# Expert attention over picked (query, expert) pairs in 11 tiles of 128, in place of all queries for all experts

## The chip, the cores and the metric

The kernel runs on the 8 cores of one Trainium2 chip, each core with its own half of one of four batch entries, without any exchange between them. The metric is the device time of the slowest core in microseconds (us). A core has a matmul engine (TensorE, PE; its weight loads are listed as PEld), VectorE (DVE), ScalarE (ACT), GpSimd (POOL), and SyncE (SP), which issues the DMAs. The engines run their own instruction lists in order and wait for one another by semaphores.

## The reference, cut to what matters

Two layers of cross attention and feed-forward on x of (4, 512, 256). The change lies in the feed-forward of the first layer, a mixture of 8 attention experts with a router that keeps two per query (scores, softmax and values run over all 512 keys of the batch entry, 16 heads of width 16):

```
chances = softmax(router(x));  top-2 experts per query, gates = their chances / their sum, others 0
for e in range(8):
    q, k, v = x @ qW[e].T + qb[e],  x @ kW[e].T + kb[e],  x @ vW[e].T + vb[e]
    y[e] = softmax(q k^T / 4) v @ oW[e].T + ob[e]
out = sum over e of gates[:, e] * y[e]
```

An expert's result counts for a query only where its gate is not zero, so of 256 x 8 = 2048 (query, expert) pairs of a core 512 count. Scores need high accuracy (their maximum is taken off exactly), so q and k are each split into three bf16 parts, laid as 96 rows, and the K and V projections are done in three fp32r products (high and low parts).

## The kernel before, in words

The stages follow each other: prepare, first attention, experts, second attention, the feed-forward with sign weights. `expert_stage` computes all 256 own queries for each expert. Per expert there are 16 steps (`STEPS`). A step has three parts: `maxima` (scores of 128 queries on partitions, two heads, 512 keys, line 1194), of which DVE takes the row maximum (line 1422); `attend` (scores again, transposed, four heads of 256 queries and 128 keys, line 1209, with three more rows that take the maximum off), of which ACT takes the exponential (line 1342); and `values` (exponentials times values and ones, four heads at a time in four column groups, line 1224). The maxima reach the query rows by way of `max_split` (four small DVE operations, lines 1432 to 1435), `row_max` (a turn by PE, line 1235), a copy by ACT (line 1396) and a DMA `move_max`.

The order of all engines comes from one list, `ALL_STEPS`. `PLAN` and `AFTER` say what stands in which of the 16 slots of a round; each engine walks the list and runs its own part of every step, so an engine's order is fixed, and a wait holds up all that is behind it on that engine. `maxima` and `attend` take turns on three pairs of PSUM banks, bank 6 holds the sums of `values`, and bank 7 (`SH`) is shared by the projections, `row_max` and the output product (`add`), one after the other (`MISC_LIST`).

`project` (line 1257) and `project_v` (line 1271) make q, k and v of a later expert; ACT copies them out (lines 1376, 1379, 1390), POOL splits them (`split_parts`, lines 1040 to 1043), and SP moves them to the 96 rows of `qs` and `ks` (`move_split`, line 1082, six DMAs each). `evacuate` and `move_out` (lines 1095, 1096) bring the sums to `nd`, `norm` (line 1443) divides, `add` (line 1307) multiplies by the output weights, and `added_up` (line 1461) adds the result, times the gate, to x. The router's steps are spread over the first rounds (`PLACED`), as only `added_up` needs them. `keep_busy` (line 117) issues matmuls whose result is not used.

## Time and profile before

| what | value |
|---|---|
| runs of the kernel | 431.58, 434.24, 434.5 us; median 434.24 |
| span of the profiled execution, slowest core (3) | 432.2 us; all cores 426.7 to 432.2 |
| busy, share of the span | PE 394.2 us (91%), DVE 308.2 (71%), ACT 247.1 (57%), POOL 183.3 (42%) |
| weight loads | 250.8 us (58%) |
| DMA | 38.10 MB, mean 88 GB/s |

The profiled execution's own time is not listed apart from its span; the span is 2.0 us under the median of the three runs, which hold what lies around it too. The span runs from the first to the last instruction of a core. The granted clock of TensorE is the share of 2.4 GHz: 1.00 is 2.4, 0.50 is 1.2 GHz.

### The profile page before, as it was taken

Reading aid. Unit: us, or ns where it says so; the run is one execution under the profiler, and the core shown is the slowest. Engines: PE = TensorE matmul, PEld = TensorE weight load, DVE = VectorE, ACT = ScalarE, POOL = GpSimd, SP = SyncE. Lnnn points to the kernel's source line nnn. Section 1 sums busy time; section 2 is a strip of 40 time slices with the busy share of each in tenths; the row PEclk is TensorE's granted clock in tenths of the full one; section 3 lists DMA queues with packets and bytes.
Section 4 is the critical chain, followed back from the end, with each engine's and each line's share of the span. In section 5 each row is a group of like instructions: output and inputs, shape, how many; then the busy total and the mean of one; then the engine's idle time right before and its main releaser. Section 6 shows DMA issues by size and latency. Waiting matters only on the chain. (4 is left out here: it accounts for less than half of the span.)

```text
span 432.2 us, 8005 instructions; the slowest of 8 cores (426.7 to 432.2 us)
## 1 busy us (share of the span) xinstructions
PE 394.2 (91%) x3130; PEld 250.8 (58%) x3130; DVE 308.2 (71%) x426; ACT 247.1 (57%) x366; POOL 183.3 (42%) x175
## 2 busy tenths in 40 slices
PE   2978895969999999999999999999999989998997
PEld 2627684747444545455455445545534535988897
DVE  3479773595889888869878777877888793564414
ACT  1314641226776776777777678577576586145422
POOL 0059230752723375377458349429222221030235
PEclk9999999597999999999999999999999999999999
DMA  6770008607127226422621711702610400000000
GB/s 146 188 260 16 2 9 216 186 17 216 38 70 198 82 65 163 121 85 87 186 80 36 204 51 55 192 19 83 169 42 14 143 19 26 14 2 2 2 0 26
DMA packets 27247, 38.10 MB, mean 88 GB/s; under 512 B 4337, under 2 KB 16969, under 8 KB 27081
## 3 DMA queue, kind: packets, MB, share of 16 engines
q1 hardware_dynamic: 27209, 37.58, 30.6%
q8 instruction: 25, 0.41, 0.4%
q14 instruction: 13, 0.11, 0.1%
HBM read 13.90 MB, written 0.26 MB: 33 GB/s over the span
## 5 line engine op out<-in xcount | busy, mean ns | idle before, releaser
L1422 DVE TENSOR_REDUCE experts_nmx<-ps 128x2 f32<-128x1024 f32 x128 | 154.0, 1219 | 38.7 <-PE ps L1194 37.7
L1342 ACT ACTIVATE experts_prob<-ps 128x1024 f32<-128x1024 f32 x128 | 131.2, 1026 | 51.3 <-PE ps L1209 50.0
L1224 PE MATMUL ps<-experts_prob,experts_vs 128*32 128x256 f32 x1024 | 81.8, 391 | 1.0 <-ACT experts_out_sb L1402 0.8
L1209 PE MATMUL ps<-experts_qs,experts_ks 99*128 99x256 bf16 x512 | 78.5, 276 | 1.1 <-DVE experts_nmx L1422 1.1
L1194 PE MATMUL ps<-experts_ks,experts_qs 96*128 96x512 bf16 x256 | 79.3, 394 | 0.0
L1209 PEld LDWEIGHTS ps<-experts_qs,experts_ks 99*128 99x128 bf16 x512 | 40.0, 98 | 56.7 <-issue 40.1
L1224 PEld LDWEIGHTS ps<-experts_prob,experts_vs 128*32 128x32 f32 x1024 | 20.2, 107 | 52.5 <-issue 44.5
L117 PE MATMUL ps<-main_const 128*128 128x128 f32 x366 | 49.5, 286 | 1.2 <-PEq L955 0.6
L117 PEld LDWEIGHTS ps<-main_const 128*128 128x128 f32 x366 | 47.0, 201 | 4.2 <-issue 3.1
L1443 DVE RECIPROCAL experts_nd<-experts_nd 128x256 f32<-128x256 f32 x16 | 27.9, 1742 | 2.4 <-DMA experts_nd<-experts_out_sb 2.4
L1040 POOL TENSOR_TENSOR experts_parts_q<-experts_raw_q,experts_parts_q 128x512 bf16<-128x512 f32 x7 | 8.2, 1168 | 45.1 <-ACT experts_raw_q L1376 45.1
L1194 PEld LDWEIGHTS ps<-experts_ks,experts_qs 96*128 96x128 bf16 x256 | 21.3, 101 | 8.9 <-ACT experts_prob L1342 2.9
L1048 POOL TENSOR_TENSOR experts_nd<-experts_nd 128x256 f32<-128x256 f32 x14 | 10.5, 749 | 37.0 <-DVE experts_nd L1443 37.0
L1257 PE MATMUL ps<-expert_weights_xh,expert_weights_w_high 128*128 128x256 f32 (+1 forms) x64 | 18.9, 377 | 6.2 <-ACT experts_raw_q L1376 5.9
L926 POOL TENSOR_TENSOR expert_weights_w_low<-expert_weights_w_raw,expert_weights_w_high 128x1024 fp32r<-128x1024 f32 x8 | 19.8, 2479 | 10.6 <-ACT expert_weights_w_high L920 10.6
L1745 POOL TENSOR_TENSOR sign_hp<-sign_hf,sign_hp 128x256 fp32r<-128x256 f32 x16 | 12.1, 774 | 26.4 <-DVE sign_hp L1735 26.4
L1056 POOL TENSOR_SCALAR experts_nd<-experts_nd,expert_weights_vb 128x256 f32<-128x256 f32 x14 | 13.2, 945 | 22.6 <-PE ps L1307 21.4
L1271 PE MATMUL ps<-expert_weights_wv_high,expert_weights_xh 128*128 128x256 f32 x64 | 20.2, 316 | 0.0
L1040 POOL TENSOR_TENSOR experts_parts_k<-experts_raw_k,experts_parts_k 128x512 bf16<-128x512 f32 x14 | 16.3, 1163 | 7.3 <-ACT experts_raw_k L1379 7.3
L1402 ACT COPY experts_out_sb<-ps 128x256 f32<-128x256 f32 x32 | 11.9, 372 | 12.8 <-PE ps L1224 12.8
L1271 PE MATMUL ps<-expert_weights_wv_low,expert_weights_xh 128*128 128x256 f32 x64 | 18.6, 290 | 0.0
L1271 PE MATMUL ps<-expert_weights_wv_high,expert_weights_xl 128*128 128x256 f32 x64 | 18.5, 289 | 0.0
(248 smaller groups left out, 644.8 us busy)
## 6 DMA issues: line engine op xcount, KB each, us to landing
experts_ks<-experts_parts_k SPq DMA_DIRECT2D x48, 256.0 KB, 4.3
experts_qs<-experts_parts_q SPq DMA_DIRECT2D x48, 128.0 KB, 2.3
expert_weights_w_raw<-in_e_qk SPq DMA_DIRECT2D x8, 512.0 KB, 4.1
experts_nd<-experts_out_sb SPq DMA_DIRECT2D x64, 64.0 KB, 1.9
expert_weights_wv<-in_e_v SPq DMA_DIRECT2D x8, 256.0 KB, 2.8
expert_weights_wo<-in_e_o SPq DMA_DIRECT2D x8, 256.0 KB, 5.1
signs_k<-in_k SPq DMA_DIRECT2D x1, 1024.0 KB, 7.3
expert_weights_w_raw<-in_a SPq DMA_DIRECT2D x2, 512.0 KB, 4.6
```

Of the source, the lines that this page charges most:

```text
L117: nc.tensor.matmul(t.ps[:, bank, 0:P], t.ident, t.ident, start=True, stop=True)
L926: nc.gpsimd.tensor_tensor(self.w_low[m % 2][:], self.w_raw[m % 2][:], self.w_high[m % 2][:].bitcast(F32), ALU.subtract)\
L1040: does.tensor_tensor(mid, raw, high, ALU.subtract)
L1056: biased = does.tensor_scalar(whole, whole, vb[:, m, c:c + 1], None, ALU.add)
L1194: last = nc.tensor.matmul(pair_of("maxima", m, a)[:, j, :], qs[m % QK_DEEP][0:SPLIT_ROWS, 2 * pair + j, q * P:(q + 1) * P], ks[m % QK_DEEP ...
L1209: last = nc.tensor.matmul(pair_of("attend", m, a)[:, j, p * SQ:(p + 1) * SQ], ks[m % QK_DEEP][:, G4 * g + h, k * P:(k + 1) * P], qs[m % QK ...
L1224: last = nc.tensor.matmul(OUT[32 * j:32 * (j + 1), :], vs[m % 2][:, k, G4 * g + j, :, :].rearrange("p d a -> p (d a)"), prob[:, k, j, :], ...
L1257: last = nc.tensor.matmul(out, w[:, col:col + P], x[:, kc, 0:n], start=part == 0 and kc == 0, stop=part == 2 and kc == KC - 1)
L1271: last = nc.tensor.matmul(SH[:, tile * D:(tile + 1) * D], x[:, kc, tok:tok + P], w[:, kc * D:(kc + 1) * D], start=kc == 0 and part == 0, s ...
L1342: nc.scalar.activation(prob[:, k, :, :].rearrange("p (j h) n -> p j (h n)", j=2), pair_of("attend", m, a), ACT.Exp, scale=DH ** -0.5).then ...
L1422: nc.vector.tensor_reduce(nmx[:, q, 2 * pair:2 * pair + 2], pair_of("maxima", m, a), AX.X, ALU.max, negate=True)\
L1443: nc.vector.reciprocal(nd[c][:, 1, :], nd[c][:, 1, :]).then_inc(inverse, 1)
```

## The change

The router runs first. A pair (query, picked expert) gets a place in its expert's list by a matmul of the 0/1 mask with a triangular matrix (`ranks`). The pairs are laid in 11 tiles of 128: tiles 0 to 7 hold the first 128 pairs of each expert, tiles 8 to 10 the pairs beyond 128 of up to three experts, which DVE finds (`picks`). For a tile, `select` makes a 0/1 matrix, `gather` multiplies the normalised queries by it, `project_q` makes q of the tile (plain fp32), `output` and `scatter` (a second 0/1 matrix, `slots`) bring the result back to the 256 queries, where `added_up` adds it. K and V are made once for each of the 8 experts, as before, and are saved to DRAM (`save_k`, `save_v`); tiles 8 to 10 fetch K, V and the q and output weights of their expert with indirect DMAs of POOL (`gather_k`, `gather_v`, `load_q`, `load_o`). A tile has 8 steps: `attend` has eight heads of 128 queries, `values` eight heads in two halves, `maxima` two heads as before. In a slot PE issues `attend` of the next step, then `maxima`, then `values` of the step before. The K and V projections now take turns with `maxima` and `attend` on the three bank pairs. The core of the diff (`+` new, `-` gone; empty lines are dropped):

```diff
+TOP, T = 2, P
+EXTRA = (SQ * TOP - E) // T
+M = E + EXTRA
...
+def round_plan(n):
+    plan = {s: [] for s in range(STEPS)}
+    for s in range(STEPS):
+        for kind, at in ("attend", s + 1), ("maxima", s), ("values", s - 1):
+            tile, a = n + (kind == "maxima") + at // STEPS, at % STEPS
+            plan[s].append((kind, tile, a))
+            if kind == "values" and a % TK == TK - 1:
+                plan[s] += [("evacuate", tile, a // TK), ("move_out", tile, a // TK)]
+    plan[0] += [("row_max", n, 1), ("max_taken", n, 1), ("move_max", n, 1), ("project", n + 2, 0), ("project_taken", n + 2, 0),
+                ("split_k", n + 2, 0), ("select", n + 2)]
+    plan[1] += [("project", n + 2, 1), ("project_taken", n + 2, 1), ("split_k", n + 2, 1), ("gather", n + 2), ("gathered", n + 2), ("gather_v", n + 1)]
+    plan[2] += [("project_q", n + 2), ("q_taken", n + 2), ("split_q", n + 2), ("norm", n - 1, 1), ("gather_k", n + 2)]
+    plan[3] += [("project_v", n + 1, 0), ("max_split", n + 1, 0), ("move_k", n + 2)]
+    plan[4] += [("project_v", n + 1, 1), ("values_taken", n + 1), ("row_max", n + 1, 0), ("max_taken", n + 1, 0),
+                ("move_max", n + 1, 0), ("output", n - 1), ("output_taken", n - 1), ("move_q", n + 2), ("save_v", n + 1)]
+    plan[5] += [("split_w", n + 3), ("scatter", n - 1), ("added_up", n - 1), ("save_k", n + 2)]
+    plan[6] += [("load_kv", n + 5), ("load_q", n + 4), ("load_o", n + 1)]
+    plan[7] += [("max_split", n + 1, 1), ("norm", n, 0)]
+    return [step for s in range(STEPS) for step in plan[s]]
...
+STATIC = ("project", "project_taken", "split_k", "move_k", "save_k", "project_v", "values_taken", "save_v", "split_w", "load_kv")
+LATE = ("gather_k", "gather_v")
...
+START = [("load_kv", 2), ("load_kv", 3), ("route_hidden", 0), ("project", 0, 0), ("project_taken", 0, 0), ("split_k", 0, 0), ("route_norm", 0),
+         ("route_turn", 0), ("project", 0, 1), ("project_taken", 0, 1), ("split_k", 0, 1), ("route_logits", 0),
+         ("route", 0, 0), ("route", 0, 1),
+         ("project_v", 0, 0), ("project_v", 0, 1), ("values_taken", 0), ("save_v", 0)]
+START += [("route", 0, i) for i in range(2, ROUTE_STEPS)]
+START += [("split_w", 2), ("move_k", 0), ("project", 1, 0), ("project_taken", 1, 0), ("split_k", 1, 0),
+          ("project", 1, 1), ("project_taken", 1, 1), ("split_k", 1, 1),
+          ("ranks", 0), ("select", 0), ("gather", 0), ("gathered", 0), ("project_q", 0), ("q_taken", 0), ("split_q", 0), ("move_q", 0), ("load_q", 2),
+          ("project_v", 1, 0), ("project_v", 1, 1), ("values_taken", 1), ("save_k", 0), ("split_w", 3),
+          ("gates_made", 0), ("move_k", 1), ("save_v", 1), ("save_k", 1)]
+BEHIND = {
+    ("maxima", 0, 5): [("gates", 0), ("gates_kept", 0)],
+    ("maxima", 0, 7): [("bias", 0), ("bias_added", 0)],
+    ("maxima", E, 1): [("load_w1", 0)],
+    ("values", M - 1, STEPS - 1): [("evacuate", M - 1, 1), ("move_out", M - 1, 1), ("context", 0)],
 }
...
+HOLDS = {"maxima": 3, "attend": 3, "project": 5, "project_v": 5}
+def pair_slots():
+    until, user, slots, before = [0] * 3, [None] * 3, {}, {}
+    for i, step in enumerate(SLOT_LIST):
+        pair = min(range(3), key=lambda p: (until[p], p))
+        slots[step], before[step] = pair, user[pair]
+        until[pair], user[pair] = max(i, until[pair]) + HOLDS[step[0]], step
+    return slots, before
...
+            def save_k(r, m):
+                r.wait(k_moved, moved_count(m))
+                r.wait(k_saved, k_saved_count(m - 1))
+                kept = k_kept[m * DH * KEPT:(m + 1) * DH * KEPT, :]
+                for g in range(KEPT):
+                    sp.dma_start(kept[g::KEPT, :], ks[m % QK_DEEP][g:SPLIT_ROWS:len(K_PARTS), :, :].rearrange("r h n -> r (h n)"))\
+                        .then_inc(k_saved, 16)
+            def save_v(r, m):
+                r.wait(v_taken, m + 1)
+                r.wait(v_saved, v_saved_count(m - 1))
+                sp.dma_start(v_kept[m * P:(m + 1) * P, :], values[m % V_DEEP][:]).then_inc(v_saved, 16)
...
+            def slots(r, j):
+                shared(r, "slots", j)
+                if 2 * j >= E:
+                    pe.wait_ge(extra_masked, 1)
+                for i, m in enumerate(range(2 * j, min(2 * j + 2, M))):
+                    out = SH[:, i * SQ:(i + 1) * SQ]
+                    nc.tensor.matmul(out, mask[:, 0, m:m + 1].broadcast_to((P, P)), lower[:], start=True, stop=False)
+                    last = nc.tensor.matmul(out[:, P:2 * P], mask[:, 1, m:m + 1].broadcast_to((P, P)), lower[:, 0:P],
+                                            start=False, stop=True)
...
+            def gather(r, m):
+                shared(r, "gather", m)
+                pe.wait_ge(selected, m + 1)
+                for c in range(KC):
+                    for k in range(TQ):
+                        last = nc.tensor.matmul(SH[:, c * T:(c + 1) * T], t.own[:, k, c * P:(c + 1) * P], sel[:, k, :],
+                                                start=k == 0, stop=k == TQ - 1)
+                last.then_inc(misc_made, 1)
+            def project_q(r, m):
+                shared(r, "project_q", m)
+                pe.wait_ge(xs_taken, m + 1)
+                pe.wait_ge(*wq_loaded(m))
+                for c in range(KC):
+                    for kc in range(KC):
+                        col = (c * KC + kc) * P
+                        last = nc.tensor.matmul(SH[:, c * T:(c + 1) * T], wq[m % 2][:, col:col + P], xs[:, kc, :],
+                                                start=kc == 0, stop=kc == KC - 1)
+                last.then_inc(misc_made, 1)
...
             def attend(r, m, a):
-                g, k = divmod(a, TK)
-                if a % (STEPS // KC) == 0:
-                    r.wait(max_moved[a // (STEPS // KC)], max_moved_count(m))
+                c, k = divmod(a, TK)
+                if k == 0:
+                    r.wait(max_moved[c], 16 * (m + 1))
                 if m == 0 and a == 0:
                     pe.wait_ge(k_ones, 16 * QK_DEEP)
                 pair_free(r, "attend", m, a)
-                for h in range(G4):
-                    j, p = divmod(h, 2)
-                    last = nc.tensor.matmul(pair_of("attend", m, a)[:, j, p * SQ:(p + 1) * SQ],
-                                            ks[m % QK_DEEP][:, G4 * g + h, k * P:(k + 1) * P],
-                                            qs[m % QK_DEEP][:, G4 * g + h, :], start=True, stop=True)
+                for h in range(HC):
+                    j, p = divmod(h, HC // 2)
+                    last = nc.tensor.matmul(pair_of("attend", m, a)[:, j, p * T:(p + 1) * T],
+                                            ks[m % QK_DEEP][:, HC * c + h, k * P:(k + 1) * P],
+                                            qs[m % QK_DEEP][:, HC * c + h, :], start=True, stop=True)
                 last.then_inc(scores, 1)
...
+            def values_step(r, m, a):
+                c, k = divmod(a, TK)
                 r.wait(exped, step_count(m, a))
                 if k == 0:
-                    r.wait(out_taken, group_count(m, g) - 1)
+                    r.wait(out_taken, two_count(m, c) - 1)
                 if a == 0:
-                    r.wait(v_taken, value_count(m, 1))
-                for j in range(G4):
-                    last = nc.tensor.matmul(OUT[32 * j:32 * (j + 1), :],
-                                            vs[m % 2][:, k, G4 * g + j, :, :].rearrange("p d a -> p (d a)"),
-                                            prob[:, k, j, :], start=k == 0, stop=k == TK - 1)
+                    r.wait(*values_in(m))
+                for u in range(2):
+                    for j in range(HC // 2):
+                        last = nc.tensor.matmul(OUT[32 * j:32 * (j + 1), u * T:(u + 1) * T],
+                                                value_columns(m, k, HC * c + HC // 2 * u + j), prob[:, k, HC // 2 * u + j, :],
+                                                start=k == 0 and u == 0, stop=k == TK - 1, skip_group_check=True)
                 last.then_inc(summed, 1)
...
+            def output(r, m):
+                shared(r, "output", m)
+                pe.wait_ge(*wo_loaded(m))
+                for c in range(KC):
+                    pe.wait_ge(normed, two_count(m, c))
+                    last = nc.tensor.matmul(SH[:, 0:D], nd[m % 2][c][:, 0, :], wo[m % 2][:, c * D:(c + 1) * D],
+                                            start=c == 0, stop=c == KC - 1)
                 last.then_inc(misc_made, 1)
...
+            def scatter(r, m):
+                if m == M - 1:
+                    keep_busy(nc, t, 5, 2)
+                shared(r, "scatter", m)
+                pe.wait_ge(y_taken, m + 1)
+                pe.wait_ge(slots_made, m // 2 + 1)
+                for k in range(TQ):
+                    last = nc.tensor.matmul(SH[:, k * D:(k + 1) * D], slot_rows[:, m % ROWS_DEEP, k * P:(k + 1) * P], ys[:],
+                                            start=True, stop=True)
+                last.then_inc(misc_made, 1)
+                if m == M - 1:
+                    keep_busy(nc, t, 5, 8)
...
+            def project_taken(r, m, c):
+                if m == 0 and c == 0:
+                    act.wait_ge(weights.bias_in, weights.bias_count)
+                r.wait(k_made, two_count(m, c))
                 if m:
+                    r.wait(k_low, two_count(m - 1, c))
+                r.wait(k_moved, moved_count(m - 1))
+                for out in (parts_k[:, 0, c, :], raw_k[:, c, :]):
+                    last = nc.scalar.activation(out, pair_of("project", m, 0)[:, c, :], ACT.Identity, bias=kb[:, c, m:m + 1])
+                last.then_inc(k_raw, 1)
...
+            def q_taken(r, m):
+                r.wait(misc_made, misc_count("project_q", m))
+                if m:
+                    r.wait(q_low, m)
+                if m == E:
+                    act.wait_ge(extra_picked, 1)
+                r.wait(q_moved, moved_count(m - 1))
+                for out in (parts_q[:, 0], raw_q):
+                    for c in range(KC):
+                        last = nc.scalar.activation(out[:, c, :], SH[:, c * T:(c + 1) * T], ACT.Identity, bias=qb[:, c, m:m + 1])
+                last.then_inc(q_raw, 1)
...
+            def values_taken(r, m):
+                r.wait(v_made, 2 * (m + 1))
+                if m >= V_DEEP:
+                    r.wait(summed, step_count(m - V_DEEP, STEPS - 1))
+                    r.wait(v_saved, v_saved_count(m - V_DEEP))
+                if m < V_DEEP:
+                    r.wait(v_ones, m + 1)
+                nc.scalar.copy(values[m % V_DEEP][:].rearrange("p (c n a) -> p c n a", c=2, a=2)[:, :, :, 0],
+                               pair_of("project_v", m, 0)).then_inc(v_taken, 1)
...
+            def fetch(out, table, rows, semaphore):
+                nc.gpsimd.indirect_dma_start(out, None, table, bass.IndirectOffsetOnAxis(rows, 0)).then_inc(semaphore, 16)
+            def gather_k(r, m):
+                r.wait(k_saved, k_saved_count(E - 1))
+                r.wait(k_fetched, fetched_count(m - 1))
+                r.wait(scores, step_count(m - QK_DEEP, STEPS - 1))
+                fetch(ks[m % QK_DEEP][0:SPLIT_ROWS, :, :].rearrange("r h n -> r (h n)"), k_kept, k_row[0:SPLIT_ROWS, m - E:m - E + 1], k_fetched)
+            def gather_v(r, m):
+                r.wait(v_saved, v_saved_count(E - 1))
+                r.wait(v_fetched, fetched_count(m - 1))
+                r.wait(summed, step_count(m - V_DEEP, STEPS - 1))
+                fetch(values[m % V_DEEP][:], v_kept, w_row[:, m - E:m - E + 1], v_fetched)
...
```

## Rows read from the trace of the kernel before

**Rows 1.** The page, busy time of each engine over the span.
```profile
PE 394.2 (91%) x3130; PEld 250.8 (58%) x3130; DVE 308.2 (71%) x426; ACT 247.1 (57%) x366; POOL 183.3 (42%) x175
```

**Rows 2.** Windows: one round of the expert stage, core 3.
```profile
242.19:277.02 34.83, 34.00 (x290) 18.22 (x288) 27.73 (x29) 25.43 (x35) 20.60 (x21) 1.00 0.35 98
```

**Rows 3.** TensorE in order of time in that round (start, length in us).
```profile
246.12 0.61 PE L1209 MATMUL ps<-experts_qs,experts_ks 99*128 99x256 bf16 x4
...
246.57 0.60 PE L1194 MATMUL ps<-experts_ks,experts_qs 96*128 96x512 bf16 x2
...
247.10 0.64 PE L1224 MATMUL ps<-experts_prob,experts_vs 128*32 128x256 f32 x8
...
247.67 0.61 PE L1209 MATMUL ps<-experts_qs,experts_ks 99*128 99x256 bf16 x4
...
250.37 0.27 PE L1235 MATMUL ps<-experts_ident,experts_nms 128*24 128x128 bf16 x2 [0.54 <-DVE experts_nms L1435]
...
256.57 0.71 PE L1257 MATMUL ps<-expert_weights_xh,expert_weights_w_high 128*128 128x512 f32 x2
...
258.04 0.61 PE L1194 MATMUL ps<-experts_ks,experts_qs 96*128 96x512 bf16 x2
...
265.56 0.37 PE L1271 MATMUL ps<-expert_weights_wv_high,expert_weights_xh 128*128 128x256 f32 x1
...
267.07 0.61 PE L1194 MATMUL ps<-experts_ks,experts_qs 96*128 96x512 bf16 x2
```

**Rows 4.** Groups of weight loads by line and shape, whole span.
```profile
L1209 PEld LDWEIGHTS ps<-experts_qs,experts_ks 99*128 99x128 bf16 x512 | 40.0, 98 | 56.7 <-issue 40.1 <-DVE experts_nmx L1422 12.9 <-DMA experts_qs<-experts_nm 0.4
...
L1235 PEld LDWEIGHTS ps<-experts_ident,experts_nms 128*24 128x24 bf16 x32 | 1.9, 90 | 13.9 <-issue 13.6 <-ACT experts_raw_k L1379 0.3
```

**Rows 5.** TensorE in order of time, first attention stage.
```profile
32.94 3.29 PE L117 MATMUL ps<-main_const 128*128 128x128 f32 x28
...
49.24 0.65 PE L409 MATMUL ps<-attn_attend_probT,attn_vd 128*32 128x128 f32 x16
```

**Rows 6.** Single lines (ns min/median/max) and groups of DVE, ACT and POOL.
```profile
L1422 DVE TENSOR_REDUCE experts_nmx<-ps x128: 1153/1224/1226, 82.3 to 347.6; 128x2 f32<-128x1024 f32 x128
...
L1433 DVE TENSOR_TENSOR experts_nm_rest<-experts_nmx,experts_nms x16: 174/1088/1133, 93.1 to 349.1; 128x16 f32<-128x16 f32 x16
...
L1443 DVE RECIPROCAL experts_nd<-experts_nd 128x256 f32<-128x256 f32 x16 | 27.9, 1742 | 2.4 <-DMA experts_nd<-experts_out_sb 2.4
...
L1342 ACT ACTIVATE experts_prob<-ps 128x1024 f32<-128x1024 f32 x128 | 131.2, 1026 | 51.3 <-PE ps L1209 50.0
...
L1390 ACT COPY experts_vs<-ps 128x512 f32<-128x512 f32 x14 | 8.8, 627 | 6.6 <-PE ps L1271 6.5
...
L1396 ACT CAST experts_nm<-ps 24x256 bf16<-24x256 f32 x14 | 4.9, 348 | 3.9 <-PE ps L1235 3.9
...
L1040 POOL TENSOR_TENSOR experts_parts_k<-experts_raw_k,experts_parts_k 128x512 bf16<-128x512 f32 x14 | 16.3, 1163 | 7.3 <-ACT experts_raw_k L1379 7.3
```

**Rows 7.** Start of the expert stage in order of time, SP, ACT and PE.
```profile
65.38 5.03 SPq L1082 DMA_DIRECT2D experts_qs<-experts_parts_q  x6
...
74.53 0.84 ACT L1376 ACTIVATE experts_parts_q<-ps,expert_weights_qkb 128x256 bf16<-128x256 f32 x2 [9.96 <-DMA experts_qs<-experts_parts_q]
...
102.14 0.92 PE L1209 MATMUL ps<-experts_qs,experts_ks 99*128 99x256 bf16 x4
```

**Rows 8.** Windows: two us of that start.
```profile
76.00:78.00 2.00, 1.85 (x4) 1.49 (x5) 1.65 (x3) 0.79 (x3) 1.83 (x2) 0.50 1.02 233
```

**Rows 9.** End of the expert stage in order of time, PE and DVE.
```profile
365.53 0.64 PE L1224 MATMUL ps<-experts_prob,experts_vs 128*32 128x256 f32 x8
...
372.87 1.89 PE L1307 MATMUL ps<-expert_weights_wo,experts_nd 128*128 128x256 f32 x8
...
374.87 0.88 DVE L1461 SCALAR_TENSOR_TENSOR main_x<-ps,main_gates,main_x 128x256 f32<-128x256 f32 x2 [3.14 <-PE ps L1307]
```

805 lines of the change are left out of this document (396 added, 409 removed).

## The prediction

> **What bounds the kernel now.** I read the page's busy times first: TensorE is busy 91% of the 432.2 us span [rows 1]. A busy matmul engine need not be the limit, so I went to the expert stage by rounds: three rounds in its middle take 34.8 us each, PE busy 34.0, DVE 27.7, ACT 25.4, POOL 20.6, at clock 1.00 [rows 2]. In PE's order of time such a round is 16 plain steps and pieces between them [rows 3]: scores for exponentials (A) from 246.12, for maxima (M) from 246.57, values (V) from 247.10, the next A at 247.67. So A costs 0.45, M 0.53, V 0.57, a step 1.55, and 16 steps 24.8 us; the other 10 us are projections, the output product and two short waits. DVE's reductions wait for PE (1.22 us in a 1.55 us step), the exponentials too (1.03) [rows 3, 6]. PE is the bound, and a change is worth what it takes from PE's list. The first M-reduction starts at 82.3 [rows 6], the first A at 102.1 [rows 7], the last V ends at 366.1 and the stage's last add at 375.75 [rows 9]. What stands ahead of 58.8 and behind 375.75 does not change.
>
> **What goes.** Each expert attended from all 256 queries, 16 steps times 8 experts = 128 steps. Now 11 tiles of 128 picked pairs at 8 steps = 88 (always 11: 512 pairs leave at most three experts above 128, so this does not hang on the data). DVE's and ACT's instruction per step keeps its size (128x1024), so these engines also do 88 of 128.
>
> **The new step.** M is unchanged, 0.53. A is 8 matmuls of 128 columns in place of 4 of 256: the same 1024 columns, twice the weight loads. No row shows a bf16 stream of 128-column matmuls with full loads. Lower bound: loads hidden, 8 x 0.055 (half of 0.45/4) = 0.45. Upper: each pair takes as long as the fp32r pairs with 256 columns in the value projection, 1.51/12 = 0.126, so 1.0. I take 0.46, as the bf16 load of 128 columns is recorded at 98 ns against 90 for one of 24 columns [rows 4]: its length hardly grows with the columns, so it should fit behind 53 ns of streaming. V is 16 records of 128 columns in place of 8 of 256; the first attention has just that shape, 16 in 0.65 us [rows 5], against 0.64 for V now, so V = 0.58. A step is 0.46+0.53+0.58 = 1.57 (1.55 to 2.1).
>
> **The pieces of a round** (n the tile attended). K projection 1.47 per chunk, 2.9; values 1.51 per half, 3.0 [rows 3]. Picking queries by a matmul with 0/1 columns and projecting them: 16 fp32 records of 128 columns at 3.29/28 = 0.118 [rows 5], with the switch 2.1. Output and scatter: 8 records of 256 columns, 1.9 for 8 [rows 9]. Slot rows 0.2, row-max turns 0.4. Gone are the fp32r query projection (1.5) and one 1.5 us output product, whose splits on ACT and POOL go too.
> Waits on PE: the turn of the second half's maxima comes after M, V, A, M, V; now it waits 0.5 [rows 3] after one more A; it becomes 0.95, since a reduction and the four splitting operations (one of them 1.09, against a free-running 0.17, as it waits on POOL [rows 6]) take 3.1. Behind it on PE stand the K projection and all of the round. The output product now shares one bank with the first half's turn, whose evacuation stands behind the value copy on ACT: two of today's 0.63 copies [rows 6] in one, 1.25, plus the copy of the turn, 0.35 [rows 6], less the 0.2 of PE's turn: 1.4 in a round with a value projection, 0.5 without. In these the first half's turn has lost its cover too (the value projection between M and it) and waits 0.9.
> So: rounds 1 to 5: 12.6+2.9+3.0+2.1+1.9+0.6+0.95+1.4 = 25.5 each, 127.5. Round 0 (no value projection, no output) 20.0. Round 6 (no K) 22.5. Rounds 7, 8: 12.6+2.1+1.9+0.7+0.95+0.9+0.5 = 19.7 each, 39.4. In round 9 DVE is the bound: 8 reductions 9.8, splits 3.3, reciprocals 1.75 [rows 6], add 0.9, and the six sign conversions (0.65 each) that now stand behind reductions, with coupling 20.5. Round 10 has no M: the exponential paces it at 1.1 a step, with pieces 12. Sum 242. Before, 102.1 to 366.1 = 264. Gain 22.
>
> **The way in.** Before, K and Q parts were moved at once, and M started at 82.3. Now the router must be through before the first query is picked: hidden, norm, logits, 20 small DVE operations at 0.17 and up, ranks, selection: to about 79. Worse, ACT takes queries of tile 0 only after K of expert 1, and that waits until all K moves of expert 0 have landed. SP issues these behind the save of expert 0's values, 1 MB. Values are taken at about 74; 2.5 MB (six K moves of 256 KB and the save) at 233 GB/s, full DMA share [rows 8], are 10.7 us: 85. Four copies of 0.69 and the query copies: 89. POOL then splits two K chunks, three operations of 1.16 each [rows 6], and Q: 8.8 us, 96 to 97 with overlap; the last three moves issue in 2.5 us and land in 2 (six took 5.03 to issue [rows 7]): M at about 100. Before, from M to A took 20 us with DMA waits and a POOL-blocked split; now half as many reductions precede, but SP stands at the save of expert 1's K, which waits for its own moves (0.77+1.5+1 MB behind the query moves, 12 to 14 us), and the first row maxima and tile 1's queries come behind that. Round 0 starts at 115 against 102.1: +13, bounds +6 (no contention, DMA above 300 GB/s) and +22 (each leg one more landing). PE idles meanwhile and will read half clock for some us, as at 76 to 78 [rows 8]; nothing of weight stands there.
>
> **Cover I count on.** Saves (1.77 MB per expert): with K moves 1.5, weights 1.0 and the rest 0.65 a round moves 4.9 MB in 25.5 us, 192 GB/s of some 233 to 270. They are hidden behind PE if the second half's maxima, issued on SP after them, land within the three steps to the next A; the cost if not is a rival. Indirect loads by POOL for the last three tiles (2.5 MB in 19.7 us) have a full round of slack. No row shows one: 0 to 3 us a tile; I take 0. **Tail:** last V to last add is 9.65 now [rows 9]; one more evacuation (0.4), scatter (1.0) and less reciprocal (half of 1.75): 10.3.
>
> **Sum.** 115 + 242 + 10.3 = 367.3 against 375.75: -8.5 on the span of 432.2, so 423.7. The runs' median lies 2.0 over the span, so 434.2 - 8.5 = 425.7; I say 426.
>
> **Rivals.**
> (1) Slow: the weight loads are not hidden. If loads run one behind the other at their recorded 98 ns [rows 4], A is 0.78, +0.32 a step, 88 steps: +28, so 454. It decides from a pair above 0.068 (A 0.54, +8 us, which eats the gain). For: today's loads never had to come faster than 107 ns. Against: 98 to 90 ns for 128 to 24 columns, and V's shape in rows 5. Chance 0.13. The Trainium skill (TensorE: Matmul & The Clock Gate, Back-to-back issue gap) has a rule on this side: about 81 ns per weight load and matmul in a sustained stream at 128 columns. By it A would be 0.65, the 88 steps 17 us longer than in my sum, the result 443; no row here shows such a pair.
> (2) Slow: the saves in SP's one queue. If the second half's maxima land behind the bulk (1.77 MB at 233 is 7.6 us against 5 of slack), each of six rounds waits about 2.4 us: +14, so 440. It decides from an issue-to-landing of over 5.5 us for these small moves. For: K moves of the start took all DMA engines [rows 8], ACT sat 9.96 us for a landing [rows 7]. Against: the mean DMA load stays below the rate seen. Chance 0.20, the longer way in (+22) put in here.
> (3) Fast: the 1.4 and 0.95 waits lie under slack of the other engines and the way in costs +6: -14, so 412. For: DVE counts 9.8+3.3+1.75+0.9 and some 2.3 for selection, copies and slots, 18 of 25.5 us, ACT 16.5 by the same count, so both have room. Against: PE is in order and the shared bank has no second copy. Chance 0.17.
> (4) Something further at the last tiles or a late start, over 447: 0.05.
> The forecast, 419 to 432, has 0.45.
>
> **How the numbers follow.** A measurement of this kernel can tell 1% from no change. That is 429.9 and 438.6. Forecast: three quarters below 429.9 (0.34), 0.11 inside; fast case 0.17 below; case 2: 0.12 inside, 0.08 above; cases 1 and 4 above, 0.18. Faster 0.51, same 0.23, slower 0.26. Cases of both signs matter: the likeliest's own range is 419 to 432; the whole, with 2 in 10 left out, 409 to 452.
>
> **What would show it.** Right: plain steps at 1.57, A's eight matmuls in 0.46, V in 0.58; rounds of 25.5 us; the first M-reduction at 100, first full round at 115; last add at 367. Wrong: A at 0.6 or more (case 1); PE idle ahead of an A until the small query-row DMA (case 2); V over 0.7; the reductions, not PE, without idle time in the rounds of late tiles; K matmuls that wait for indirect loads.

## The result and the profile after

The changed kernel took 458.09 us (median of 4 runs, 456.09 to 458.82) against 434.37 for the kernel before on the same chip: a ratio of 1.054, 95% interval 1.049 to 1.060. The prediction said 426 with a range to 452. It was wrong in sign, and outside its range.

In some runs cores show a lower granted clock than the rest and take longer; the runs with such a die are left out of the times below, and those cores out of "cores", the median span of all other cores of a set of runs, which is the only measure common to all experiments: 428.7 before, 452.5 after. A run lasts as long as its slowest core, and the changed kernel's cores spread over 14 us (443 to 457), those of before over 8. "Eight cores" stands for the mean over the eight cores of one profiled execution. A "turn" is PE's `row_max`, one for each half of a tile's heads, and a round is measured from one second-half turn to the next. The changed kernel was run in this set only; in the sets of the experiments the kernel before lies between 428.3 and 429.4 by cores, so a difference of 1 or 2 us from the changed kernel is not shown.

The profiled execution took 458.56, its span is 456.8. First the busy times of the page, answering to [rows 1]:

```profile
PE 366.6 (80%) x3675; PEld 272.8 (60%) x3675; DVE 256.6 (56%) x471; ACT 197.7 (43%) x323; POOL 165.1 (36%) x178
```

PE lost 28 us of work, as it should, and no engine took its place as the bound: the span grew by 25 with every engine idler (only PE's weight loads, which run beside its matmuls, grew, from 250.8 to 272.8). So the time went into waits. The DMA queues moved 59.18 MB in place of 38.10. Next, windows (start and end, span, busy time of PE, PE's weight loads, DVE, ACT and POOL, granted clock, DMA share, GB/s) of a round with projections, of round 7, which has none, and of two stretches of 4 us inside that one:

```profile
224.70:249.30 24.60, 23.35 (x274) 16.58 (x274) 15.79 (x25) 14.21 (x24) 14.42 (x15) 1.00 0.62 191
```

```profile
300.90:328.90 28.00, 18.59 (x243) 12.16 (x234) 13.71 (x23) 10.52 (x17) 6.78 (x10) 0.88 0.64 166
```

```profile
316.00:320.00 4.00, 2.28 (x30) 1.40 (x28) 2.49 (x4) 1.02 (x1) 0.00 (x0) 1.00 0.93 207
```

```profile
320.00:324.00 4.00, 0.00 (x0) 0.00 (x0) 0.00 (x0) 0.00 (x0) 0.00 (x0) 0.63 1.03 218
```

The round with projections took 24.6 us, PE busy 23.35. Round 7, in which PE has 5 us less to do, took 28.0. In the last window no engine ran at all, while the DMA engines were busy throughout (share 1.03). In order of time (start, length, engine; in brackets the idle time and its releaser), PE, SP and POOL in that stretch:

```profile
311.99 1.00 POOL L1702 DMA_INDIRECT experts_ks<-k_kept,experts_k_row  x1 [0.17 <-issue]
312.62 0.22 PE L1318 MATMUL ps<-experts_ident,experts_nms 128*24 128x128 bf16 x1 [0.76 <-issue]
313.62 0.78 SPq L1091 DMA_DIRECT2D experts_qs<-experts_nm  x1
314.50 3.86 SPq L1072 DMA_DIRECT2D experts_qs<-experts_parts_q  x6
314.58 0.97 POOL L1702 DMA_INDIRECT expert_weights_wo<-in_e_o,experts_w_row  x1 [1.59 <-PE ps L1326]
317.64 0.64 PE L1308 MATMUL ps<-experts_prob,experts_values 128*32 128x128 f32 x16
324.23 1.04 PE L1292 MATMUL ps<-experts_qs,experts_ks 99*128 99x128 bf16 x8 [5.95 <-DMA experts_qs<-experts_nm]
```

POOL issues the gather of 1.5 MB of kept keys at 311.99. At 312.62 PE turns the row maxima, and SP issues their move, 6 KB, at 313.62, half a microsecond behind ACT's copy. It lands 10.6 us later, if the end of PE's wait is taken as the landing. PE stands in front of the scores, behind them stand all values and maxima, and after such a gap the clock is at its lower level (0.63 in the window of the gap; PE's step from 324.23 takes 2.84 us, the usual one 1.56). The list of DMA issues gives the times to landing of the indirect loads, the median of three each:

```profile
experts_ks<-k_kept,experts_k_row POOLq DMA_INDIRECT x3, 11.4
experts_values<-v_kept,experts_w_row POOLq DMA_INDIRECT x3, 7.5
```

PE's waits by releaser (sum, times, longest) give the cost:

```profile
PE ps L1292 <- DMA experts_qs<-experts_nm: 31.1, 10, 6.0
PE ps L1278 <- DMA experts_qs<-experts_parts_q: 14.3, 2, 12.6
PE ps L1326 <- ACT experts_nm L1439: 8.0, 9, 1.1
```

Of the 31.1 us, 24.6 lie in rounds 6 to 10: 3.62, 2.36, 5.95, 1.23, 5.92, 4.08, 1.47. No wait of PE ends with a gather itself.

### The profile page after: what moved, and what is told of

It is laid out like the page before. It is cut to its first block and busy times, and to the rows that moved or that the text cites. A ratio compares the mean times of both kernels' runs of the same rounds, so it can differ in the third digit from the quotient of the medians.

```text
span 456.8 us, 9119 instructions; the slowest of 8 cores (443.4 to 456.8 us)
## 1 busy us (share of the span) xinstructions
PE 366.6 (80%) x3675; PEld 272.8 (60%) x3675; DVE 256.6 (56%) x471; ACT 197.7 (43%) x323; POOL 165.1 (36%) x178
## 2 busy tenths in 40 slices
DMA packets 34932, 59.18 MB, mean 130 GB/s; under 512 B 5971, under 2 KB 22187, under 8 KB 32683
## 5 line engine op out<-in xcount | busy, mean ns | idle before, releaser
L1468 DVE TENSOR_REDUCE experts_nmx<-ps 128x2 f32<-128x1024 f32 x88 | 106.8, 1215 | 95.3 <-PE ps L1278 95.0
L1389 ACT ACTIVATE experts_prob<-ps 128x1024 f32<-128x1024 f32 x88 | 90.2, 1026 | 87.9 <-PE ps L1292 85.4
L1292 PE MATMUL ps<-experts_qs,experts_ks 99*128 99x128 bf16 x704 | 58.2, 229 | 31.7 <-DMA experts_qs<-experts_nm 31.1
L1278 PE MATMUL ps<-experts_ks,experts_qs 96*128 96x512 bf16 x176 | 57.1, 409 | 14.4 <-DMA experts_qs<-experts_parts_q 14.3
L1308 PE MATMUL ps<-experts_prob,experts_values 128*32 128x128 f32 x1408 | 59.0, 288 | 0.2 <-ACT experts_prob L1389 0.2
L1308 PEld LDWEIGHTS ps<-experts_prob,experts_values 128*32 128x32 f32 x1408 | 34.5, 112 | 37.2 <-issue 35.8
L953 POOL TENSOR_TENSOR expert_weights_w_low<-expert_weights_w_raw,expert_weights_w_high 128x1024 fp32r<-128x1024 f32 x8 | 19.9, 2482 | 35.4 <-ACT expert_weights_w_high L947 28.6
L1058 POOL TENSOR_TENSOR experts_parts_k<-experts_raw_k,experts_parts_k 128x512 bf16<-128x512 f32 x16 | 18.6, 1162 | 38.8 <-ACT experts_raw_k L1408 38.8
L1504 DVE RECIPROCAL experts_nd<-experts_nd 128x128 f32<-128x128 f32 x22 | 20.8, 946 | 9.6 <-DMA experts_nd<-experts_out_sb 9.6
L1264 PE MATMUL ps<-expert_weights_w_high,expert_weights_xh 128*128 128x256 f32 x64 | 21.1, 329 | 0.0
L1264 PE MATMUL ps<-expert_weights_w_high,expert_weights_xl 128*128 128x256 f32 x64 | 19.3, 302 | 0.0
L1061 POOL TENSOR_TENSOR experts_parts_k<-experts_raw_k,experts_parts_k 128x512 bf16<-128x512 f32 x16 | 18.5, 1159 | 1.3
```

The lines of the kernel that those rows point to most:

```text
L953: nc.gpsimd.tensor_tensor(self.w_low[m % 2][:], self.w_raw[m % 2][:], self.w_high[m % 2][:].bitcast(F32), ALU.subtract)\
L1058: does.tensor_tensor(mid, raw, high, ALU.subtract)
L1061: does.tensor_tensor(low, raw, mid, ALU.subtract).then_inc(low_sem, 1)
L1264: last = nc.tensor.matmul(out[:, tile * D:(tile + 1) * D], x[:, kc, tok:tok + P], w[:, KW + kc * D:KW + (kc + 1) * D], start=kc == 0 and p ...
L1278: last = nc.tensor.matmul(pair_of("maxima", m, a)[:, j, :], qs[m % QK_DEEP][0:SPLIT_ROWS, 2 * a + j, :], ks[m % QK_DEEP][0:SPLIT_ROWS, 2 * ...
L1292: last = nc.tensor.matmul(pair_of("attend", m, a)[:, j, p * T:(p + 1) * T], ks[m % QK_DEEP][:, HC * c + h, k * P:(k + 1) * P], qs[m % QK_D ...
```

## The experiments

All are edits of the changed kernel; the diffs show the lines that matter, "..." marks a cut. "G" stands for the gathers as cause, "Q" for SP's queue, "L" for anything else in the late rounds. In the changed kernel rounds 6 to 9 take 103.9 us and rounds 1 to 5 take 123.7 (eight cores).

**1. No gathers.**

```diff
-        keys_in = lambda m: (k_moved, moved_count(m)) if m < E else (k_fetched, fetched_count(m))
-        values_in = lambda m: (v_taken, m + 1) if m < E else (v_fetched, fetched_count(m))
+        keys_in = lambda m: (k_moved, moved_count(min(m, E - 1)))
+        values_in = lambda m: (v_taken, min(m + 1, E))
-                          "gather_k": gather_k, "gather_v": gather_v, "load_q": load_q, "load_o": load_o})
+                          "load_q": load_q, "load_o": load_o})
```

> Leaves out the six indirect loads of kept keys and values; the three last tiles attend over whatever their buffers hold, so the output is not the reference's. Theory G (the missing time is the bulk of these loads, 2.5 MB a tile, on the shared DMA engines, with the small row-max move landing behind them): the scores for exponentials waited 3.62, 2.36, 5.95, 1.23, 5.92, 4.08 and 1.47 us for that move in the last rounds, 24.6 in all, and paid some 3 more at half clock; all goes, so 431 to 434. Theory Q (the row-max moves are late because SP issues them late, behind its own list): nothing changes, 455 to 459. Theory L (the late rounds are long for another reason, such as the products' shared bank): under 8 us gone, over 450.

432.1 us, ratio to the kernel before 0.999 (0.992 to 1.005); cores 426.5, 26 less. Rounds 6 to 9 take 81.2 us in place of 103.9, and rounds 1 to 5 stay (123.2, eight cores). The window between two first-half turns in the late rounds:

```profile
303.00:322.40 19.40, 17.63 (x239) 11.50 (x239) 15.67 (x25) 10.70 (x17) 5.15 (x9) 1.00 0.20 50
```

19.4 us, clock 1.00, where the prediction had 19.7. Theory G holds; L is out. Yet even so the kernel is no faster than the one before: the rest of the miss lies elsewhere (experiments 4 and 5).

**2. Row-max moves on ACT's queue.**

```diff
-                sp.dma_start(qs[m % QK_DEEP][SPLIT_ROWS:MAX_ROWS, c * HC:(c + 1) * HC, :], nm[c][:]).then_inc(max_moved[c], 16)
+                act.dma_start(qs[m % QK_DEEP][SPLIT_ROWS:MAX_ROWS, c * HC:(c + 1) * HC, :], nm[c][:]).then_inc(max_moved[c], 16)
```

> The row-max moves are issued by ACT right behind its copy instead of by SP; nothing else changes. Theory G: the late waits stay, as those moves were issued by SP within 1.3 us of the copy and were under way for up to 10 us; what goes is the waits of the rounds with projections, where SP issued them 4 to 8 us after the copy (0.97, 2.24 and part of the 3.28 us at the first exponentials): 452 to 456. Theory Q: the 24.6 us of late waits go too: 430 to 436.

449.9 and 448.5 us, cores 442.9, 10 less. More than expected, but there are still late waits for row-max moves (the first line), and others had gone over to the queries' moves (the second):

```profile
290.00 1.03 PE L1292 MATMUL ps<-experts_qs,experts_ks 99*128 99x128 bf16 x8 [4.92 <-DMA experts_qs<-experts_nm]
...
346.09 1.03 PE L1278 MATMUL ps<-experts_ks,experts_qs 96*128 96x512 bf16 x2 [7.07 <-DMA experts_qs<-experts_parts_q]
```

Over the eight cores PE's waits for row-max moves behind round 5 fell from 21.0 to 6.7 us, yet rounds 6 to 9 took 102.9 us against 103.9: waits for the queries' moves (7.4 us) and for DVE's splitting of the maxima (6.8) came in their place. So SP's queue (Q) is not what makes the late rounds long. It does delay moves: in the changed kernel the move of the turn at 196.51 was issued at 201.02, behind SP's other issues, and landed 6.2 us later, for which PE waited 2.24 us until 207.25. On eight cores this is small: rounds 1 to 5 took 122.5 us with ACT's queue, 123.7 without, and the rest of the gain lies in the start, in rounds 0 and 10 and in what differs from run to run.

The traces of this run show which moves wait. ACT began most issues just ahead of POOL's nearest gather: of 33 that began 0.16 to 0.9 us ahead of it, none made PE wait; all 15 that began behind it (0.3 to 2.8 us) did, and landed 8.2 to 11.8 us after their issue.

**3. Gathers behind the row-max moves.**

```diff
+                r.wait(max_taken, two_count(m - 2, 1))     # in gather_k, now in plan[1]
+                r.wait(max_taken, two_count(m, 0))         # in gather_v, now in plan[4]
```

> The gathers stay whole, but the keys' gather is issued right behind the second half's row-max move and the values' gather right behind the first half's, each held back by a wait on the row-max copy, so no gather lies ahead of a row-max move. Theory G: most of the late waits go; 12 to 20 us less, 438 to 446. Theory Q or L: 455 to 459. A rival inside G: the maxima or the values products then wait for the gathers themselves, which start up to 5 us later; then 448 to 458 with waits on the gathers in place of those on the row-max moves.

450.25 us, cores 442.7, 10 less. All of the gain but some 2 us lies in rounds 6 to 9: 95.2 us in place of 103.9 (eight cores). The time is that of the rival inside G, but no wait for a gather came, so neither expectation holds. Waits of 5.53 and 5.08 us for row-max moves stayed on the profiled core. The traces say why: the gather waited for the same copy as the move, and where SP had other issues to finish first, POOL was ahead.

```profile
295.02 0.78 SPq L1091 DMA_DIRECT2D experts_qs<-experts_nm  x1
295.48 1.00 POOL L1702 DMA_INDIRECT experts_ks<-k_kept,experts_k_row  x1 [0.18 <-issue]
...
304.56 1.05 POOL L1702 DMA_INDIRECT experts_values<-v_kept,experts_w_row  x1 [0.77 <-ACT experts_nm L1439]
305.11 0.89 SPq L1091 DMA_DIRECT2D experts_qs<-experts_nm  x1
...
314.45 1.03 PE L1292 MATMUL ps<-experts_qs,experts_ks 99*128 99x128 bf16 x8 [5.53 <-DMA experts_qs<-experts_nm]
```

The move of 295.02, 0.46 us ahead of a gather of 1.5 MB, made nobody wait; that of 305.11, 0.55 us behind one of 1 MB, took 9.3 us. Over the eight cores of the changed kernel and of experiments 2 and 3, 58 moves of row maxima with a gather within 5 us began 0.16 us or more ahead of it: 4 made PE wait, 0.8 us at most. Of 86 that began less than 0.14 us ahead, or behind it, 85 did.

**4. The start reordered** (queries of tile 0 ahead of the keys of expert 1; saves of expert 0 behind its key moves, of expert 1 behind the first row-max move).

```diff
+    ("move_max", 0, 0): [("save_v", 1), ("save_k", 1)],
-START += [("split_w", 2), ("move_k", 0), ("project", 1, 0), ("project_taken", 1, 0), ("split_k", 1, 0),
+START += [("split_w", 2), ("move_k", 0),
...
-          ("ranks", 0), ("select", 0), ("gather", 0), ("gathered", 0), ("project_q", 0), ("q_taken", 0), ("split_q", 0), ("move_q", 0), ("load_q", 2),
+          ("ranks", 0), ("select", 0), ("gather", 0), ("gathered", 0), ("project_q", 0), ("q_taken", 0), ("split_q", 0), ("move_q", 0), ("load_q", 2),
+          ("project", 1, 0), ("project_taken", 1, 0), ("split_k", 1, 0),
```

> Start reordered: queries of tile 0 are picked, projected and moved ahead of the key projection of expert 1, the values of expert 0 are saved behind the moves of its keys, and keys and values of expert 1 are saved behind the first row-max move. Theory: the first maxima waited 12.59 us for the moved queries, 10 of them because ACT stood at the landing of 2.5 MB before it came to the queries; they start at 91 instead of 99.9 and the first exponentials at 109 to 112 instead of 116.5: 450 to 454. Rival: the time comes back at the next wait (keys of expert 1, first row-max move behind their 1.5 MB): 456 to 460.

448.5 us in a single run, a little less than the theory had; cores 444.3, 8 less: scores for the first exponentials at 106.86 instead of 116.53, of which 4.41 us were given back at the maxima of tile 1. On eight cores they begin 12.4 us earlier, 9.3 are left at the second half's turn, and the late rounds stay (104.5). The first output began at 154.76 instead of 162.40.

**5. No gathers and no saves** (`save_k`, `save_v` and the waits on them out as well).

> Beside the six gathers also the saves of keys and values (1.77 MB an expert, 14 MB) are left out, so the three last tiles attend over stale data and the output is not the reference's. Against the run without gathers: if the saves are hidden in the rounds with projections, only the way in gains, as 1 MB less lies ahead of the key moves: 3 to 6 us less, 427 to 431. If they cost a wait in each of six rounds (rival 2 of the prediction): 14 to 18 us less.

423.3 us, ratio 0.980 (0.974 to 0.985), cores 418.4: 8 less than experiment 1. All of it lies in the way in and round 0. Maxima and scores for exponentials start here at

```profile
93.45 1.89 PE L1277 MATMUL ps<-experts_ks,experts_qs 96*128 96x512 bf16 x4 [6.69 <-DMA experts_qs<-experts_parts_q]
...
107.93 0.62 PE L1291 MATMUL ps<-experts_qs,experts_ks 99*128 99x128 bf16 x8 [0.16 <-DMA experts_qs<-experts_nm]
```

against 103.11 and 118.99 in experiment 1 (on eight cores 93.6 and 107.4 against 98.8 and 115.2), and rounds 1 to 5 take 123.2 us in both. In experiment 1, with all the saves, the outputs from 163.90 on follow each other by 24.6, 24.3 and 24.7 us without a wait for a move. Saves are hidden in the rounds, as predicted, and cost some 9 us up to the second half's turn of tile 0, where the prediction had seen them inside its +13.

**6. One step of slack.**

```diff
-        for kind, at in ("attend", s + 1), ("maxima", s), ("values", s - 1):
+        for kind, at in ("attend", s), ("maxima", s), ("values", s - 2):
```

> Scores for exponentials and values products each stand one step later in PE's order (the normalisations too), so a row-max move has 4 steps instead of 3 before PE needs it. Theory G (moves land late behind the gathers, by 1.2 to 6 us each): each of the six late waits is about 1.6 us shorter, one step more of filling at the end: 5 to 8 us less than the changed kernel. Theory L (late rounds long for another cause): no gain, 0 to 2 us more.

449.67 us, 8.4 less; cores 441.9. As G expects and a little more. Rounds 6 to 9 are 9.8 us shorter, PE's late waits for row-max moves are down from 21.0 to 0.6 us, and waits for DVE's splitting (7.0) and the queries' moves (4.0) took part of their place; rounds 1 to 5 became 2.7 us longer (eight cores).

**7. Gathers in four pieces** (`element_offset` picks the quarter of the columns).

> Each gather of kept keys or values is issued as four indirect loads of a quarter of the columns, back to back at the same place: the same bytes, elements of 4 KB and 2 KB instead of 16 and 8 KB. If the small move suffers from the length of the elements it stands behind, the late waits shrink to under 1 us each, some 20 us less. If it suffers from the bytes in flight (theory G as bandwidth), nothing changes within 3 us, or it gets 1 to 3 us slower by POOL's three further issues of 1 us each.

450.4 and 454.9 us, cores 446.2, 6 less. Neither expectation fits. The waits for row-max moves in rounds 6 to 10 did shrink from 24.6 to 4.8 us on the profiled core, with the same bytes, so bytes alone don't make these waits. Two things differ, and the run doesn't separate them: the elements (what the gather takes in one stretch from a row) are a quarter as long, and only the first piece is issued ahead of the move, the others behind it. The queries' moves, which come last, now waited instead (3.48 and 2.80 us there, 9.2 us on eight cores).

**8. Output one step later** (with its scatter).

> Only the output product and the scatter move one step later. In every round from the first output on, PE waited 1.12 us (0.34 in late rounds) in front of the output for the bank that the first half's turn had just used. Theory: a step's work lies between now, the wait goes, six times 1.12 and four times 0.4: 6 to 8 us less than the changed kernel. Rival: the slack is eaten by the next wait (second half's maxima or the row-max move 1.1 us closer): 0 to 2 us less.

456.5 us, ratio 1.056, 1.6 less; cores 449.6, 3 less. The rival: a wait of 1.12 us is worth little where the next is waiting behind it.

**9. Half of each gather.**

> Each gather of kept keys brings the first half of the heads only, each of kept values the first half of the columns (1.25 MB a tile instead of 2.5); the rest of the buffers is stale, so the output is not the reference's. Theory G with slack (a wait appears only for what outlasts some 5 us): more than half of the loss goes, 15 to 20 of the 24 us, 438 to 443. If every MB costs alike: 12 us, 446. If the number of indirect loads costs and not their bytes: nothing, 456.

438.64 us, ratio 1.011 (1.007 to 1.015), 19.5 less; cores 432.6, 19.9 of the 26 that the gathers cost. Rounds 6 to 9 take 85.4 us (eight cores), 18.5 of the 22.7. So half of the gathers makes some four fifths of the loss go: most of what is left fits under the slack. The number of indirect loads is the same, so it is not that. But an element is half as long here too (8 and 4 KB), so this isn't shown of the bytes alone.

**10. Combinations with the result unchanged.** Start and slack together:

> Reordered start and one step of slack together. Measured alone they gave 8 us each. If they are independent, 442 (439 to 445); if the time that the start gives back is lost again at the late tiles, 448 to 450.

444.33 us, cores 436.9, 15.6 less, where 8.2 and 10.6 add up to 18.8: nearly independent. With pieces and ACT's queue as well:

> Reordered start, one step of slack, gathers in four pieces and row-max moves on ACT's queue. Pieces cut the waits for row-max moves from 23 to 5 us but gave 6 back at the queries' moves; with a step of slack most of that is covered: 434 to 440. If the 3.6 MB a late round are what limits, no better than start and slack alone: 441 to 444.

447.9 us, cores 442.9: 6 worse than without, and worse than either expectation. On the profiled core PE waited 7.3 us in front of the output for POOL's normalisation, which stood behind eight indirect issues of about a microsecond (3.39 and 2.32 at the worst two). Two steps of slack, with pieces:

> Reordered start, gathers in four pieces, scores and values two steps later, output and scatter one step later. A second step of slack takes another 1.5 us from each late wait and costs one step at the end: 435 to 440. Where the rounds of the late tiles are bound by their bytes, no better than one step: 441 to 445.

471.8 us. Here POOL's normalisation held the output for 24.0 us in all, 2.2 in each round with projections, which then took 28 us at a granted clock of 0.88 to 0.94. Slack for one move had been taken from another chain.

**11. Saves of expert 1 behind the queries of tile 1**, on top of start and slack:

> As the kernel with reordered start and one step of slack (444.3), but keys and values of expert 1 are saved only behind the query moves of tile 1, for which PE stood 7.64 us at 112.88; the normalisation of the first half stands one step later too. Theory (SP stood at the saves of expert 1, which wait for its key moves): 437 to 440. Rival (the key moves' own bytes hold the queries up): under 2 us.

Cores 431.9, 5 less than without; the normalisation of the first half stands a slot later too, which the run doesn't separate. What was left in the late rounds had changed its name (core 6 of this run, DVE and PE):

```profile
292.79 0.95 DVE L1508 RECIPROCAL experts_nd<-experts_nd 128x128 f32<-128x128 f32 x1 [4.58 <-DMA experts_nd<-experts_out_sb]
...
294.67 0.26 PE L1322 MATMUL ps<-experts_ident,experts_nms 128*24 128x128 bf16 x1 [5.26 <-DVE experts_nms L1485]
```

The chain of waits says DVE, but DVE itself had stood for the moved sums, again a small move beside a gather, with the splitting of the row maxima behind it.

**12. Values kept without their ones** (POOL packs and unpacks, 0.5 MB instead of 1).

> As e14, and values are kept without the ones between them: POOL packs them into a buffer of 512 KB, from which they are saved, and unpacks them behind the gather, which can then start most of a round earlier. Bytes per late tile 3.1 instead of 3.6 MB. Half of the gathered bytes took 19.5 of 24 us away; a fifth less, and early: 6 to 12 us less than e14, 427 to 433. Rival: POOL's two copies of 1 to 2.4 us come into the way of the normalisation and the splits: no better than e14.

> The reordered start and the staged values without the step of slack. If slack and bytes work on the same waits, the step is worth less than its 8 us now: 430 to 436. If they are independent, 436 to 441.

Cores 435.1 with the step of slack and 441.1 without it: 3 worse than experiment 11. The rival came true in the time: the bytes saved did not pay for two more copies on POOL. Where these bit is not shown.

**13. The waiting reciprocal moved behind the splitting**, output and scatter one step later as in experiment 8.

The diff is against experiment 11's kernel:

```diff
-    plan[3] += [("norm", n - 1, 1)]
-    plan[3] += [("project_v", n + 1, 0), ("max_split", n + 1, 0), ("move_k", n + 2)]
+    plan[3] += [("project_v", n + 1, 0), ("max_split", n + 1, 0), ("norm", n - 1, 1), ("move_k", n + 2)]
```

> As the kernel with the saves of expert 1 behind (its undisturbed cores had a median span of 431.9), and DVE's reciprocal of the second half's sums stands behind the splitting of the first half's maxima instead of ahead of it, output and scatter one step later. Theory (a late landing held DVE, DVE held the row-max turn): PE's 12.5 us of waits at that turn in the late rounds shrink to under 4, and the 1.12 us at each output go: cores at 418 to 424, run 422 to 428, faster than the kernel before. Rival (the late rounds are bound by their 3.6 MB): the wait moves on to the output or the scores, cores at 429 to 432.

> As e17 with the row-max moves issued by ACT. If SP's issue time still delays them, 1 to 4 us less than e17; if not, ACT's 0.8 us an issue costs 0 to 3 us more.

Cores 427.3, between the two expectations, and with ACT's queue 423.1, 4.2 less in the same set. The second was measured again:

> The same kernel as e18. From its undisturbed cores (median 423.1, the slowest of a run some 5 to 8 us above): 430 to 432 against 434, a ratio of 0.99 to 0.995. If the spread of the cores eats the gain: 1.00.

Cores 422.5; both sets together 422.7 (58 cores) against 428.7 (106 cores) for the kernel before in the same sets, standard errors of the means 0.5 and 0.2. Where all four cores of a die count, its slowest took 423.6 to 428.3 us against 428.9 to 434.2 before. So by cores this version is about 1.4% shorter than the kernel before. For the metric, the slowest core of a whole run, this is not shown: whole runs took 443.1 and 444.2 us (medians of six each) and all hold cores that are left out here, and the 430 to 432 expected were not met. All loads and saves are kept in it: 30 of the changed kernel's 452.5 by cores were order.

## Why the prediction was wrong

**The step that failed** is the cover for the indirect loads: "Indirect loads by POOL for the last three tiles (2.5 MB in 19.7 us) have a full round of slack ... 0 to 3 us a tile; I take 0." The loads themselves had that slack; PE waited for none of them. What had too little were the 6 KB row-max moves issued behind them, and that cost 24.6 us of waits on the profiled core and 22.7 us of rounds 6 to 9 on eight cores. I had asked whether the gather comes in time, not whom it delays. Leaving the gathers out gave 432.1 us, leaving out the saves too 423.3.

**Mechanism seen, place missed.** Rival 2 named just this (a small move lands behind bulk, decisive above 5.5 us from issue to landing; by its own terms the wait would be 2.6 us a round, not 2.4) but tied it to the saves of rounds 1 to 6 and to SP's one queue. There the saves cost nothing that shows (rounds 1 to 5 take 123.2 us with and without them, experiments 1 and 5); the moves at the late tiles took 5.4 to 10.6 us. So its 440 was no bound, and case 4, "something further at the last tiles", got 0.05 without a mechanism. The mean rate wouldn't have shown it: 2.5 MB of gathers, 0.5 of weights and 0.6 of moves in 19.7 us are 183 GB/s, no more than the 192 of the rounds with saves. Rival 2's own sum, put to the gather, would have: 1.5 MB at 233 GB/s are 6.4 us, issued just ahead of a move with 5 us to go.

**Step by step:**

| Step | predicted | measured, core 6 |
|---|---|---|
| first maxima | 100 | 99.90 |
| first full round begins | 115 | 121.3 |
| plain step (A, M, V) | 1.57 (0.46, 0.53, 0.58) | 1.56 (0.46, 0.52, 0.58) |
| wait for output / second half's turn | 1.4 / 0.95 | 1.12 / 0.1 |
| round 0 | 20.0 | 22.9 |
| rounds 1 to 5 | 127.5 | 127.6 |
| round 6 | 22.5 | 27.3 |
| rounds 7, 8 | 39.4 | 55.2 |
| round 9 | 20.5 | 22.0 |
| round 10, to the last V | 12 | 13.7 |
| last V to last add | 10.3 | 10.3 |

Rounds are measured between second-half turns (123.13, 146.06, then 273.61 after round 5, 300.90, 328.89, 356.04, 378.06); the last V ends at 389.9, and to round 10 the 1.8 us are added by which the first of these turns lies behind the first full round's begin. (115 is compared with the scores at 121.31; those of the very first step, which the 102.1 of before stand for, came at 116.53.) The differences are 6.3 in the way in, 2.9 in round 0 and 23.7 in rounds 6 to 10: 32.9. The prediction had -8.5; -8.5 + 32.9 = +24.4, and the span went from 432.2 to 456.8.

**Luck in rounds 1 to 5.** Their sum is right on the profiled core only, and by errors that cancel: the five took 24.7, 25.8, 28.2, 24.6 and 24.3 us where 25.5 each was predicted. The three without a wait for a move are shorter by 0.9 to 1.2, as the turn waited 0.1 and not 0.95 and the output 1.12 and not 1.4; the other two waited 0.97 and 2.24 us for a row-max move, the longer one with part of the round at the lower clock (0.94 in the mean). On eight cores the five take 123.7 us, 3.8 less than predicted. Without the gathers the late rounds do come out near the prediction: 22.7, 38.2 and 20.4 us (experiment 1, eight cores) against 22.5, 39.4 and 20.5.

A step of the rounds, PE in order of time, answering to [rows 3], and a last add answering to [rows 9]:

```profile
221.42 0.62 PE L1292 MATMUL ps<-experts_qs,experts_ks 99*128 99x128 bf16 x8
221.88 0.60 PE L1278 MATMUL ps<-experts_ks,experts_qs 96*128 96x512 bf16 x2
222.40 0.64 PE L1308 MATMUL ps<-experts_prob,experts_values 128*32 128x128 f32 x16
222.98 0.62 PE L1292 MATMUL ps<-experts_qs,experts_ks 99*128 99x128 bf16 x8
```

```profile
399.34 0.88 DVE L1523 SCALAR_TENSOR_TENSOR main_x<-ps,main_gates,main_x 128x256 f32<-128x256 f32 x2 [4.82 <-PE ps L1338]
```

Eight scores issue in 0.46 us, 57 ns a pair, beside loads of 98 ns: rival 1 is out, and so for this stream is the figure of about 81 ns a pair at 128 columns in the Trainium skill (TensorE: Matmul & The Clock Gate, Back-to-back issue gap). The measurement decides.

**The way in** began on time, but its last leg, from the first maxima to the first full round, was 6.3 us longer than the 15 predicted. In it the first row-max move landed 3.4 us after its issue, and the clock was at its lower level from 116 to 126 (granted 0.51):

```profile
116.53 1.03 PE L1292 MATMUL ps<-experts_qs,experts_ks 99*128 99x128 bf16 x8 [3.28 <-DMA experts_qs<-experts_nm]
```

This lies within the bound of +22. That much of it was order and saves, experiments 4, 5 and 11 show.

**Open:** why experiment 12 lost, how much of each late wait is bytes and how much the length of elements, why a start 0.16 us ahead of a gather is enough, and the ratio of whole runs of the last version.

## What to carry to other kernels

When a change adds bulk transfers, list the small moves that PE needs within a few microseconds of them, and price their delay, not only the bulk's own arrival. If the wait goes from one engine to the next as you mend it, follow it back to the transfer: an engine that waits for a landing in the middle of its list hands the delay to all behind it, so put that wait last, begin the small move's issue ahead of the bulk's, give it a step more of slack, and look whether each issue takes time of an engine that others wait for. To find out what the bulk costs, leave it out once, and half of it once.

## What the runs showed of the hardware

**A small move beside a gather.** A 6 KB move took 10.6 us from issue to landing while a gather of 1.5 MB with elements of 16 KB was in flight at a DMA share of 0.93 to 1.03. What told the moves that waited from the others was which issue began first: of 58 that began 0.16 us or more ahead of a gather within 5 us 4 made PE wait, 0.8 us at most, and of 86 others 85 did (changed kernel, experiments 2 and 3, all cores). Four pieces with elements of 4 KB cut the waits to a fifth (experiment 7). By the Trainium skill (DMA: Bandwidth & Descriptors, Queues, rings and completion order) each DMA engine takes turns between queues, but a whole packet of descriptors at a time; these runs agree with that, though none shows packets. Its section Issuing engines are not separate DMA queues says that DMAs of the scalar, sync and gpsimd engines run on the same 16 DMA engines whichever started them, and that a further issuing engine saves only the time of issuing. Experiment 2 agrees: ACT's earlier issue let most row-max moves land in time, and rounds 6 to 9 were 1.0 us shorter, with the other moves late instead.

**Indirect loads** take POOL about 1 us each to issue whatever their size (0.94 and 1.00 us on average for quarters, 1.00 and 1.12 for whole ones), and the gathers of 1.5 and 1 MB took 11.4 and 7.5 us to land, where the saves of 1 MB took 4.5.
